# Block indices copied first in VectorE's iteration of the sorted expert blocks

## The chip, the core and the metric

The kernel runs on one core of one Trainium2 chip. The metric is device time in microseconds (us), from the first to the last instruction of one execution plus what the measurement adds around it. A profile is one execution seen by the hardware profiler: a start and a duration for each instruction of TensorE (PE; its weight loads are listed as PEld), VectorE (DVE), ScalarE (ACT), GpSimd (POOL) and for each transfer. SyncE (SP) only issues transfers.

## What is computed

Two layers, each an attention part and a feed-forward part of experts, over x of 8 x 256 tokens of 128 numbers:

```python
x = x + _L0_xattn_ref(_layernorm(x), ctx, ctx, ...)
x = x + _L0_ffn_ref(_layernorm(x), ...)      # attention, then 8 experts, 2 for each token
x = x + _L1_xattn_ref(_layernorm(x), ctx, ctx, ...)
x = x + _L1_ffn_ref(_layernorm(x), ...)      # 8 experts with a capacity, 2 for each token
```

The change lies in the experts of the first layer. There each token goes through its two best experts:

```python
hid = silu(t @ w1[e]) * (t @ w3[e])          # 128 -> 256
y_e = hid @ w2[e]                            # 256 -> 128
y   = sum over the two experts of gate * y_e
```

## The kernel before

The 4096 pairs of a token and an expert are sorted by expert into 40 blocks of 128 rows, so that one block needs one expert's weights. An expert's last block is padded, and some of the 40 are empty; which row of the table `token_rows` in HBM a padded place reads is row 0, and a padded place writes nothing. Two small tables, computed just ahead by VectorE, hold a column for each block: `from_row` (which rows to gather) and `to_row` (where the results go). `BLOCKS` is 40, `RING` is 8: block b uses buffer b mod 8 for its gathered rows (`block_in`), results (`block_y`) and the two index columns `in_from` and `out_to`.

Each engine runs the blocks through a pipeline that is written out by lags. `run_blocks` calls, in iteration b, each of an engine's stages with block b minus its lag, in the order in which they are listed. The first 8 iterations are written out, then a loop in the program runs 4 turns of 8 iterations, then 6 more are written out. In iteration b:

- GpSimd: `fetch(b)`, an indirect DMA that gathers the rows of block b by `in_from` (L627), then `send(b-6)`, an indirect DMA that scatters the results of block b-6 by `out_to` (L634).
- TensorE: loads the expert numbers of two blocks into registers (L1684), then `tokens(b-2)` (transposes the gathered rows, L1697), `turn(b-5)` (L1714), `down(b-6)` (L1723), `up(b-3)` (L1705).
- ScalarE: copies tokens(b-2) (L840) and turn(b-5) (L852) out of PSUM, and computes silu of up(b-3) (L846).
- VectorE: `hidden(b-4)` (silu times the other half, L1125), `weigh(b-6)` (the result of down times the gate, L1130), and `find(b)` (the two index columns of block b copied into their buffers, L1119).

What ties them together: fetch(b) waits for the semaphore `block_info` of find(b) and for weigh(b-8); tokens(b) waits for the gather of block b to land; weigh(b) waits for down(b); send(b) waits for weigh(b). find(b) overwrites buffers that block b-8 used, so in the loop it waits until that block's gather and scatter have landed:

```python
def find(b):
    b.wait(dve, block_loaded[b.ring], 16 * b.turn)
    b.wait(dve, block_sent[b.ring], 16 * b.turn)
    for to, table in ((in_from, from_row), (out_to, to_row)):
        dve.tensor_copy(to[b.ring][:], table[:, bass.ds(b.idx, 1)]).then_inc(F["info"], 1)
...
run_blocks(dve, (4, hidden), (6, weigh), (0, find))
...
run_blocks(pool, (0, fetch), (6, send))
...
run_blocks(pe, (3, expert_up), (6, expert_down), (2, tokens), (5, turn), (6, down), (3, up))
```

After the last scatter has landed, SyncE fetches all results back (L459), VectorE adds them to X (L1146), and the second layer's attention begins.

Of the kernel before, what the change touches and what calls it, by code (L numbers as in the profile page):

```python
# [198 lines left out]
def run_blocks(eng, *stages):  # L199

    for b in range(RING):
        for lag, what in stages:
            if b >= lag:
                what(Block(0, b - lag))
    with eng.Fori(0, BLOCKS // RING - 1) as r:
        for j in range(RING):
            for lag, what in stages:
                what(Block(r + 1, j - lag))
    for b in range(BLOCKS, BLOCKS + max(lag for lag, _ in stages)):
        for lag, what in stages:  # L210
            if b - lag < BLOCKS:
                what(Block(0, b - lag))
# [9 lines left out]
def program(nc, x, ctx_in, w_square, biases, g1, g2, w_down, w_qk, w_v, w_up, router, w1, w2, w3,  # L222
            gate_w, c_fc, c_proj, consts, rope_tables, head_masks, token_rows, block_out, out):

    with ExitStack() as stack:  # L225
# [844 lines left out]
        def experts_dve(dve, n):  # L1070
# [37 lines left out]
            dve.wait_ge(s["lg_sb"], 4)  # L1108
            gates(dve, n)
            (queues_dve if n else blocks_dve)(dve)  # L1110

        def blocks_dve(dve):
# [8 lines that stand above are left out]
            def hidden(b):  # L1121
                dve.wait_ge(F["silu"], b.idx + 1)

                b.wait(dve, F["h_turned"], b.idx - 1)
                dve.tensor_tensor(block_h[b.par], block_s[b.par], ST[b.par][:, 0, 2 * P:4 * P], ALU.mult)\  # L1125
                    .then_inc(F["hid"], 1)

            def weigh(b):
                dve.wait_ge(F["down"], b.idx + 1)
                dve.tensor_scalar(block_y[b.ring], (OT, W[2])[b.par][:, 0:P], block_in[b.ring][:, D:ROW], None, ALU.mult)\  # L1130
                    .then_inc(F["y"], 1)

            run_blocks(dve, (4, hidden), (6, weigh), (0, find))

            dve.wait_ge(merged, 4)
            add_back(dve, 0)

        def add_back(dve, n):
            for r in range(4):
                tiles = slice(4 * r, 4 * r + 4)  # L1140
                back, before_it = back_in[r]
                dve.wait_ge(back, before_it + 16 * CHOICES * (n + 1))
                for k in range(CHOICES):
                    if k:
                        dve.wait_ge(F["sum"], 4 * CHOICES * n + CHOICES * r + k)
                    dve.tensor_tensor(X[:, tiles, :], X[:, tiles, :], added[k][:, tiles, :], ALU.add).then_inc(F["sum"], 1)  # L1146
            dve.wait_ge(F["sum"], 4 * CHOICES * (n + 1))
# [720 lines left out]
```

## Time and profile before

| | |
|---|---|
| time, median of 3 runs | 945.11 us (941.88 to 945.52) |
| the profiled execution | 946.09 us, of which the span is 944.3 us |
| busy in the span | PE 686.2, PEld 488.0, DVE 541.8, ACT 381.7, POOL 310.7 us |
| the sorted blocks, 428 to 556 us of the span | PE 86.90, DVE 37.69, ACT 42.28, POOL 79.28 us busy, 40 blocks |

A row of the timeline reads: start in the span, duration, engine, line, operation, output<-inputs, and in brackets how long the engine sat idle just before and what ended that wait ("issue": nothing that the profile shows). The first gather starts at 430.94 us, the last scatter at 549.59 us. Gathers are counted from 0: the one of block b is the b-th row of L627.

### The profile page before, as it was taken

Reading aid. Unit: us, or ns where it says so; the run is one execution under the profiler, and the core shown is the slowest. Engines: PE = TensorE matmul, PEld = TensorE weight load, DVE = VectorE, ACT = ScalarE, POOL = GpSimd, SP = SyncE. Lnnn points to the kernel's source line nnn. Section 1 sums busy time; section 2 is a strip of 40 time slices with the busy share of each in tenths; the row PEclk is TensorE's granted clock in tenths of the full one; section 3 lists DMA queues with packets and bytes.
Section 4 is the critical chain, followed back from the end, with each engine's and each line's share of the span. In section 5 each row is a group of like instructions: output and inputs, shape, how many; then the busy total and the mean of one; then the engine's idle time right before and its main releaser. Section 6 shows DMA issues by size and latency. Waiting matters only on the chain. (4 is left out here: it accounts for less than half of the span.)

```text
span 944.3 us, 18212 instructions
## 1 busy us (share of the span) xinstructions
PE 686.2 (73%) x6284; PEld 488.0 (52%) x6285; DVE 541.8 (57%) x1384; ACT 381.7 (40%) x664; POOL 310.7 (33%) x407
## 2 busy tenths in 40 slices
PE   2699999937999999505777623888888864179980
PEld 2588777725777676403444312555556534047650
DVE  4777776526787864583333231788888746702113
ACT  2266556413555565202333301266665542023320
POOL 2323111022332210423767622222332001376772
PEclk9999999966999999556999965599999995569996
DMA  6800000000000000050111242000000000521115
GB/s 201 247 7 8 6 0 1 2 0 1 2 2 1 0 2 2 0 90 23 47 46 46 41 133 68 7 7 7 7 0 1 1 1 5 88 53 38 47 50 147
DMA packets 40339, 33.89 MB, mean 36 GB/s; under 512 B 4712, under 2 KB 34747, under 8 KB 40277
## 3 DMA queue, kind: packets, MB, share of 16 engines
q1 hardware_dynamic: 35156, 23.56, 9.9%
q0 software_dynamic: 5120, 9.50, 4.3%
q8 instruction: 40, 0.66, 0.3%
q14 instruction: 23, 0.18, 0.1%
HBM read 21.47 MB, written 12.62 MB: 36 GB/s over the span
## 5 line engine op out<-in xcount | busy, mean ns | idle before, releaser
L989 DVE TENSOR_REDUCE row_max<-W 128x4 f32<-128x512 f32 (+1 forms) x320 | 205.4, 684 | 74.0 <-PE W L1482 55.0
L767 ACT ACTIVATE PT<-ST 128x768 f32<-128x768 f32 (+1 forms) x192 | 161.9, 879 | 83.6 <-PE ST L1514 57.3
L1479 PE MATMUL W<-KS,QS 96*128 96x256 bf16 (+1 forms) x768 | 134.7, 270 | 24.3 <-DVE KS L981 8.3
L1479 PEld LDWEIGHTS W<-KS,QS 96*128 96x128 bf16 x768 | 73.1, 102 | 64.3 <-issue 15.7
L1510 PE MATMUL ST<-QS,KS 128*128 128x256 bf16 x384 | 101.7, 277 | 2.6 <-DVE QS L1008 2.1
L1533 PE MATMUL OT<-PT,VA 128*32 128x256 f32 (+1 forms) x1536 | 89.1, 350 | 1.0 <-ACT PT L767 1.0
L1482 PE MATMUL W<-const_b 128*128 128x128 bf16 x512 | 84.9, 227 | 0.0
L551 POOL TENSOR_TENSOR qk_s<-qk_s,qk_t 128x256 f32<-128x256 f32 (+1 forms) x16 | 15.9, 994 | 187.8 <-DVE qk_t L954 187.8
L1461 PE MATMUL W<-const_b,parts 128*96 128x128 bf16 x640 | 58.0, 239 | 12.9 <-POOL parts L571 9.0
L535 POOL TENSOR_TENSOR rstd<-var_eps,half_neg 128x2 f32<-128x2 f32 x24 | 16.9, 704 | 139.6 <-DVE var_eps L916 139.6
L757 ACT ACTIVATE KS<-W,hmask 96x1024 bf16<-96x1024 bf16 (+1 forms) x64 | 53.0, 891 | 20.5 <-PE W L1461 20.2
L1461 PEld LDWEIGHTS W<-const_b,parts 128*96 128x96 bf16 x640 | 47.4, 136 | 24.9 <-DVE row_max L989 10.9
L1533 PEld LDWEIGHTS OT<-PT,VA 128*32 128x32 f32 x1536 | 40.1, 109 | 32.3 <-issue 7.3
L1514 PE MATMUL ST<-const_b 128*128 128x128 bf16 x256 | 56.4, 220 | 0.0
L1513 PE MATMUL ST<-QS,KS 128*128 128x128 bf16 x256 | 56.4, 220 | 0.0
L1512 PE MATMUL ST<-const_b 128*128 128x128 bf16 x256 | 56.4, 220 | 0.0
L1482 PEld LDWEIGHTS W<-const_b 128*128 128x128 bf16 x512 | 52.4, 102 | 0.2
L627 POOL DMA_INDIRECT PT<-token_rows,in_from x40 | 39.0, 974 | 31.8 <-DVE out_to L1119 21.6
L706 ACT ACTIVATE xcT<-W 128x512 f32<-128x512 f32 (+1 forms) x24 | 12.6, 525 | 88.4 <-PE W L1394 62.3
L561 POOL TENSOR_TENSOR rest<-qk_s,parts 128x256 f32<-128x256 f32 (+1 forms) x48 | 28.7, 619 | 52.5 <-ACT parts L737 52.5
L634 POOL DMA_INDIRECT block_out<-PT,out_to x40 | 40.3, 1008 | 15.6 <-issue 11.6
L1705 PE MATMUL ST<-w_sb,TT 128*128 x80 | 45.2, 649 | 0.0
(247 smaller groups left out, 1410.1 us busy)
## 6 DMA issues: line engine op xcount, KB each, us to landing
token_rows<-rows SPq DMA_DIRECT2D x4, 1032.0 KB, 11.5
w_sb<-block_out SPq DMA_DIRECT2D x16, 256.0 KB, 4.2
ctx<-in_ctx SPq DMA_DIRECT2D x16, 128.0 KB, 2.2
w_sb<-in_L_ffn_w SPq DMA_DIRECT2D x2, 1024.0 KB, 7.1
cf_sb<-in_L_ffn_c_fc SPq DMA_DIRECT2D x1, 2048.0 KB, 15.2
block_out<-zero_row SPq DMA_DIRECT2D x1, 2048.0 KB, 9.1
out<-X SPq DMA_DIRECT2D x4, 256.0 KB, 2.9
const_f<-const_c SPq DMA_DIRECT2D x1, 672.5 KB, 8.1
```

The costliest lines, as they stand in the source:

```text
L757: last = act.activation(dst[:, 0:L.quad, j, :], bank, ACT.Copy, scale=hmask[0:MROW, col + j:col + j + 1])
L767: act.activation(PT[p % 4][:, :, 0:L.cols], ST[p % 2][:, :, 0:L.cols], ACT.Exp, scale=L.scale).then_inc(s["exp"], 1)
L989: dve.tensor_reduce(row_max[:, i, h:h + k], bank[:, 0:k * t].rearrange("p (h t) -> p h t", t=t), AX.X, ALU.max).then_inc(s["w_dve"], 1)
L1461: last = pe.transpose(bank[0:MROW, g * S + i * P:g * S + (i + 1) * P], parts[m.par][:, "QK".index(name), c:c + MROW], ident_b)
L1479: last = pe.matmul(bank[:, j * t:(j + 1) * t], QS[m.par][0:MROW, h // L.per_group, i * P:(i + 1) * P], KS[m.par][0:MROW, h, 0:t], start=Tr ...
L1482: last = pe.matmul(bank[:, j * t + i * P:j * t + (i + 1) * P], ident_b, masks[:, mask_of(L, i), :], start=False, stop=True)
L1510: last = pe.matmul(bank[:, 0:S], KS[b.par][:, h, 0:P], rhs, start=True, stop=not L.causal)
L1512: pe.matmul(bank[:, 0:P], ident_b, masks[:, 3 + mask_of(L, 0), :], start=False, stop=True)
L1513: pe.matmul(bank[:, S:S + P], KS[b.par][:, h, P:S], rhs[:, P:S], start=True, stop=False)
L1514: last = pe.matmul(bank[:, S:S + P], ident_b, masks[:, 3 + mask_of(L, 1), :], start=False, stop=True)
L1533: last = pe.matmul(OT[32 * g:32 * g + 32, (q // 2) * S + lo:(q // 2 + 1) * S], VA[b.par][:, j, h, :], PT[(h // 2) % 4][:, h % 2, src:src + ...
L1705: pe.matmul(ST[b.par][:, 0, :], block_xT[b.par], w13_sb[:, bass.ds(expert["up"], 1), :], start=True, stop=True)\
```

## The change

VectorE's three stages are listed in another order, so that find(b) comes first in iteration b, ahead of hidden(b-4) and weigh(b-6), instead of behind them. Nothing else differs: the same instructions, waits and buffers on every engine.

```diff
-            run_blocks(dve, (4, hidden), (6, weigh), (0, find))
+            run_blocks(dve, (0, find), (4, hidden), (6, weigh))
```

On VectorE, in the iterations that are written out ahead of the loop: the copies of block 4 (the + rows; `from_row` and `to_row` are the tables, `in_from` and `out_to` the buffers) against hidden(0), the first row that waits for ScalarE's silu:

```order
 L1119 COPY in_from<-from_row 128x1
 L1119 COPY out_to<-to_row 128x1
+L1119 COPY in_from<-from_row 128x1
+L1119 COPY out_to<-to_row 128x1
 L1125 TENSOR_TENSOR TT<-TT,ST 128x256 [waits block_silu]
 L1119 COPY in_from<-from_row 128x1
```

The copies of block 4 now stand ahead of hidden(0), those of block 5 ahead of hidden(1), and so on: each pair moves one iteration up.

On VectorE, where the program enters the loop (L205 is the loop's own branch; the ISA row of L1119 holds the wait for the scatter and the gather that used this buffer before):

```order
-L1119 COPY in_from<-from_row 128x1
-L1119 COPY out_to<-to_row 128x1
 L205 UNCONDITIONAL_BRANCH
 L205 ISA
+L1119 ISA [waits block_sent0,block_loaded0]
+L1119 COPY in_from<-from_row 128x1
+L1119 REGISTER_ALU
+L1119 COPY out_to<-to_row 128x1
+L1122 REGISTER_ALU
 L196 REGISTER_ALU [waits block_silu]
 L1125 TENSOR_TENSOR TT<-TT,ST 128x256 [waits block_h_turned]
 L1130 TENSOR_SCALAR PT<-OT,PT 128x128 [waits block_down]
```

Each find of the loop, with its wait for a scatter, now stands in front of a hidden and a weigh that stood in front of it.

## Rows read from the trace of the kernel before

**Rows 1.** Windows: one turn of the loop; stretch, length, busy (count) PE, PEld, DVE, ACT, POOL, clock, DMA share, GB/s.

```profile
470.00:492.00 22.00, 16.83 (x72) 9.10 (x72) 7.44 (x33) 8.26 (x24) 16.10 (x17) 1.00 0.18 48
```

**Rows 2.** The gathers, L627: ns, what ended GpSimd's waits (us, times), landing.

```profile
L627 POOL DMA_INDIRECT PT<-token_rows,in_from x40: 940/972/1212, 430.9 to 537.2; - x40
...
  DVE out_to L1119: 21.6, 10
  issue: 10.1, 30
...
DMA to landing us min/median/max: 2.4/2.6/3.9
```

**Rows 3.** The scatters, L634, in the same form.

```profile
L634 POOL DMA_INDIRECT block_out<-PT,out_to x40: 980/1012/1022, 446.0 to 549.6; - x40
...
DMA to landing us min/median/max: 2.1/2.3/2.9
```

**Rows 4.** Timeline of GpSimd: gathers 4, 8, 11, 13, 16, scatter 10, gathers 24, 38.

```profile
439.53 0.94 POOL L627 DMA_INDIRECT PT<-token_rows,in_from  x1 [3.62 <-DVE out_to L1119]
...
450.37 0.97 POOL L627 DMA_INDIRECT PT<-token_rows,in_from  x1 [0.77 <-issue]
...
458.15 0.97 POOL L627 DMA_INDIRECT PT<-token_rows,in_from  x1 [0.30 <-issue]
...
464.66 0.97 POOL L627 DMA_INDIRECT PT<-token_rows,in_from  x1 [1.63 <-DVE out_to L1119]
...
473.43 0.97 POOL L627 DMA_INDIRECT PT<-token_rows,in_from  x1 [1.25 <-DVE out_to L1119]
474.70 1.01 POOL L634 DMA_INDIRECT block_out<-PT,out_to  x1 [0.30 <-issue]
...
495.17 0.97 POOL L627 DMA_INDIRECT PT<-token_rows,in_from  x1 [1.24 <-DVE out_to L1119]
...
534.48 0.97 POOL L627 DMA_INDIRECT PT<-token_rows,in_from  x1 [1.19 <-DVE out_to L1119]
```

**Rows 5.** TensorE's waits ahead of L1697 from 440 to 550 us: us, times.

```profile
  DMA PT<-token_rows,in_from: 23.3, 32
```

**Rows 6.** Timeline of TensorE, L1697: blocks 4, 11, 17, 18, 34, 36, 38, 39.

```profile
442.28 0.30 PE L1697 MATMUL W<-const_f,PT 128*128 128x128 f32 x1 [0.59 <-DMA PT<-token_rows,in_from]
...
462.18 0.30 PE L1697 MATMUL W<-const_f,PT 128*128 128x128 f32 x1 [1.71 <-DMA PT<-token_rows,in_from]
...
478.78 0.30 PE L1697 MATMUL W<-const_f,PT 128*128 128x128 f32 x1 [0.57 <-DMA PT<-token_rows,in_from]
...
481.28 0.30 PE L1697 MATMUL W<-const_f,PT 128*128 128x128 f32 x1 [0.43 <-DMA PT<-token_rows,in_from]
...
525.84 0.30 PE L1697 MATMUL W<-const_f,PT 128*128 128x128 f32 x1 [1.59 <-DMA PT<-token_rows,in_from]
...
532.00 0.30 PE L1697 MATMUL W<-const_f,PT 128*128 128x128 f32 x1 [1.41 <-DMA PT<-token_rows,in_from]
...
538.16 0.30 PE L1697 MATMUL W<-const_f,PT 128*128 128x128 f32 x1 [1.39 <-DMA PT<-token_rows,in_from]
...
540.83 0.30 PE L1697 MATMUL W<-const_f,PT 128*128 128x128 f32 x1 [0.64 <-DMA PT<-token_rows,in_from]
```

**Rows 7.** Timeline of VectorE: weigh(10), a copy of block 16, hidden(13), a copy of block 17.

```profile
472.02 0.35 DVE L1130 TENSOR_SCALAR PT<-OT,PT 128x128 f32<-128x128 f32 x1 [1.58 <-PE OT L1723]
...
472.41 0.15 DVE L1119 COPY out_to<-to_row 128x1 int32 x1
...
473.46 0.42 DVE L1125 TENSOR_TENSOR TT<-TT,ST 128x256 f32<-128x256 f32 x1 [0.89 <-ACT TT L846]
...
474.96 0.14 DVE L1119 COPY out_to<-to_row 128x1 int32 x1
```

**Rows 8.** TensorE's register loads of expert numbers, L1684, in ns.

```profile
L1684 PEldq TENSOR_LOAD <-block_ei x80: 295/303/493, 433.9 to 546.5; - x80
```

**Rows 9.** Timeline behind the last scatter: SyncE fetches the results back.

```profile
551.79 5.91 SPq L459 DMA_DIRECT2D w_sb<-block_out  x8
```

## The prediction

> **What bounds the kernel now.** I read the blocks' loop first, by windows: in 22 us TensorE is busy 16.83 us, at a granted clock of 1.00 (2.4 GHz), and GpSimd 16.10 us [rows 1]. Neither is full, so the pace is set by who waits for whom. GpSimd's own rows say most of it: a gather takes 0.97 us, a scatter 1.01 us, and 0.30 us lie between any two [rows 4], 2.59 us for a block. Of 40 gathers 30 follow at GpSimd's own pace; 10 wait for VectorE's index copies, 21.6 us in all [rows 2], the first of these ahead of all blocks.
>
> TensorE's first work in an iteration is to transpose gathered rows. Where they lie ready longest it sits idle 0.43 us ahead of it (block 18 [rows 6]), and that it needs for itself: two register loads of 0.303 us [rows 8] stand on its sequencer between the last matmul of an iteration and this transpose. The profile names the gather for 32 of its waits, 23.3 us [rows 5]. For blocks 11, 34, 36 and 38 they are 1.71, 1.59, 1.41 and 1.39 us; for ordinary ones little over the 0.43 (block 17: 0.57) [rows 6]. The four gathers are slow: block 11 is issued at 458.15 [rows 4] and used at 462.18 [rows 6], 4.03 us later, block 38 at 534.48 and 538.16, 3.68 us, where the median landing is 2.6 us [rows 2]. Padded places all read row 0, and the last six blocks are the ones that can be empty; that this is the reason is my reading, the delay is the rows'.
>
> A slow gather hurts twice. It holds TensorE in iteration b+2, hence down(b-4), hence weigh(b-4), and behind weigh stands find(b+2): gather 13 starts 1.63 us late behind gather 11, gather 38 1.19 us late behind 36 [rows 4]. So in the tail the gathers feed a loop: gather, TensorE two iterations on, weigh, find, next gather. The same loop catches GpSimd where the program's loop starts over (gathers 16 and 24, 1.25 and 1.24 us).
>
> **The change, part by part.** Nothing is added or removed: the 80 copies of 0.14 to 0.15 us [rows 7] keep their count and their waits. What moves is find(b): from behind weigh(b-6) to behind weigh(b-7), one iteration (about 2.6 us) up, as far as its own wait for the scatter of block b-8 lets it.
>
> That wait, first. Say the scatter of block b-8 starts at s. GpSimd then does a gather and a scatter and comes to gather b at s + 1.31 + 1.27 + 1.31 = s + 3.89 (each with its 0.30). Through VectorE: landing at s + 2.3 [rows 3], two copies at most 0.30 us, and 0.87 us from the end of a copy (472.41 + 0.15 [rows 7]) to a gather that waited for it (473.43 [rows 4]): s + 3.47. So find(b) is in time by 0.42 us, and VectorE no longer holds GpSimd. With the longest landing, 2.9 us, it would be 0.18 us late.
>
> Behind find, VectorE's queue now holds hidden(b-4) and weigh(b-6). Hidden(13) is ready at 473.46 [rows 7], 2.55 us ahead of where gather 17 follows scatter 10 (474.70 + 1.01 + 0.30 [rows 4]), that is at s + 1.34; find ends about s + 2.6 and can delay it by 1.3 us. Turn(13) wants it one iteration before block 17's transpose at 478.78 [rows 6], near 476.3: some 2.4 us to spare. Weigh(10) ends at 472.37 [rows 7] and its scatter starts at 474.70, 2.33 us later, less 0.87 us of signal: 1.4 us to spare. Where that cover is gone, the excess is paid on each of 32 looped blocks.
>
> Where the time comes from, on TensorE's path:
> - *Ramp.* Gather 4 waits 3.62 us for copies behind hidden(0) [rows 4]; after the change it follows gather 3 at once. TensorE's wait for it is 0.59 us [rows 6]. I take 0.5 us, as the row names nothing else; bounds 0 and 0.6. GpSimd gains more: gather 8 is at 450.37 [rows 4] because find(8) stands behind weigh(2); behind weigh(1) GpSimd's own order decides, and I estimate 448.6 from its durations, a lead of 1.8 us.
> - *Slow gathers.* Their waits over 0.43 us are 1.28 + 1.16 + 0.98 + 0.96 = 4.4 us. The lead covers most of the 1.1 to 1.4 us by which they land late. For block 11: its gather at 448.6 + 3 x 2.59 = 456.4, usable 4.03 us later at 460.4; TensorE could be there at 462.18 - 1.28 - 0.5 (ramp) - 0.4 (ordinary waits) = 460.0, so 0.4 us remain. I take 4.0 us; bounds 2.0 (half exposed) and 4.4.
> - *Ordinary iterations.* Of the 23.3 us, 6.1 us are the four slow ones; 17.2 us over 28 waits are 5.2 us more than 28 x 0.43. Part of that is TensorE's own, where its loop starts over; between neighbours within a turn (blocks 17 and 18) it is 0.14 us. I count 19 ordinary ones at 0.1 us: 1.9 us; bounds 0 and 5.2. GpSimd lets this through: its 2.59 us are more than the 2.50 us from block 17 to 18 [rows 6], but a turn of 8 blocks takes 21.74 us now (473.43 to 495.17) and GpSimd needs 20.7 us, plus at most 0.47 us for its branch (0.77 less 0.30, gather 8 [rows 4]).
>
> The sum is 0.5 + 4.0 + 1.9 = 6.4 us. From block 39's transpose (540.83 [rows 6]) on the drain is the same work, and behind the last scatter one chain leads on: the results come back from 551.79 [rows 9], and the second layer starts from them. So the gain reaches the end whole: 946.09 - 6.4 = 939.7 us for the profiled execution. That one lies 1.0 us above the median of the runs; on the median it is 945.11 - 6.4 = 938.7 us.
>
> **Rivals.**
> - *The small waits are TensorE's own.* Then the ordinary 1.9 us stay: 945.1 - 4.5 = 940.6 us. For it: they are not much over the 0.43 us of register loads. Against: the spread between neighbours, 0.57 and 0.43 [rows 6].
> - *GpSimd keeps no lead.* If its branch, or scatters that land late, eat the 0.42 us of room, GpSimd paces the loop as now and the slow gathers stay more than half exposed: 0.5 + 1.5 = 2.0 us, 943.1 us. For it: the room is small. Against: 2.3 us is the median landing.
> - *A new wait in front of VectorE's work (slower).* If find's wait for the scatter becomes the loop, two blocks cost landing + 0.30 + 0.87 + 1.27 us. At 2.3 us that is 4.74 us, 2.37 us per block, under 2.59. It sets the pace from a landing of 2.74 us on, and from 3.14 us it has eaten the gain (0.2 us on 32 blocks). At 3.4 us it is 2.92 us per block, 32 x 0.33 = 10.6 us against 6.4: 949.3 us. Against: no scatter takes over 2.9 us [rows 3].
> - *Copies that hold up GpSimd (slower).* If GpSimd could not work while VectorE copies, and the new place put the copies on GpSimd's instructions where they missed them before, each block would cost up to 0.30 us more, 40 x 0.30 = 12 us less 6.4: 950.7 us. Against: a copy at 474.96 [rows 7] lies inside the scatter of 474.70 to 475.71 already [rows 4], and all 40 scatters take 0.980 to 1.022 us [rows 3]. The Trainium skill (SBUF — State Buffer, "SBUF: two separate sides") says that a VectorE operation in a mode that uses both ports locks GpSimd out, so that it can't write DMA descriptors; by that rule such a copy might stretch a scatter, and for copies of this size the trace does not agree: 1.01 us with a copy inside, 1.012 the median.
>
> **How the numbers follow.** The forecast has 0.60, the first rival 0.18, the second 0.10, the new wait 0.05, the copies 0.02, and 0.05 is left for what I don't see. The likeliest is 938.7 us. The bounds of the terms give gains of 2.0 to 10.2 us, 934.9 to 943.1 us, the upper one with all of TensorE's own branch in it; and the median of three runs can lie 1 to 2 us off, as theirs spread over 3.6 us. Range: 936.0 to 943.4 us. About 0.5%, 4.7 us, is what a measurement of this kernel can tell from no change: faster by more means under 940.4. The forecast lies there in 9 of 10 cases, the first rival in 4 of 10: 0.54 + 0.07, and 0.03 of the unseen, 0.64. Slower: the two last rivals and 0.01, 0.08. Within: 0.28.
>
> **What would show it.** In the profile after: hardly a gather behind the first waits for VectorE's copies; gather 8 near 448.6 us, gathers 2.6 us apart within a turn, gather 38 some 6 us before 534.48; TensorE's waits ahead of L1697 near 0.43 us, those of blocks 34, 36 and 38 gone, block 11's below 1 us; hidden up to 1.3 us behind its silu with nobody waiting for it; the return of the results near 545.4 us. I am wrong if gathers wait for copies that wait for scatters, if TensorE waits for hidden, if gathers or scatters take longer to land when they are closer together, or if the gain is there at the return of the results and the second layer loses it.

## The result: 935.05 us, faster than the range allowed

| | before | changed |
|---|---|---|
| median (lowest to highest), 7 runs each | 944.86 us (941.84 to 945.62) | 935.05 us (933.66 to 939.42) |
| ratio of the times, 95% interval | | 0.9905 (0.989 to 0.9921) |
| profiled execution: time, span, mean clock | 946.09, 944.3 us, 0.864 | 933.66, 931.8 us, 0.871 |
| expert blocks' stage: first gather to first fetch of results | 120.86 us | 113.54 us |
| span outside this stage | 823.42 us | 818.24 us |

The forecast was 938.7 us, the range 936.0 to 943.4 us. The sign came as forecast, and the stage gained its time in the way that was forecast; the median lies 0.95 us below the range. In this pair of profiles the stage gained 7.3 us, where the sum said 6.4 us; the rest of the 12.5 us between the two spans lies outside it.

**The profile after.** The windows of one turn of the loop (columns as in [rows 1]):

```profile
464.00:486.00 22.00, 16.93 (x73) 9.21 (x73) 8.37 (x35) 8.27 (x24) 16.82 (x18) 1.00 0.18 48
```

GpSimd does 18 transfers in 22 us where it did 17 [rows 1]. Its gathers, L627:

```profile
L627 POOL DMA_INDIRECT PT<-token_rows,in_from x40: 941/973/1212, 428.0 to 526.9; - x40
...
  DVE out_to L1119: 10.2, 3
  issue: 6.7, 22
  DVE PT L1130: 5.4, 15
...
DMA to landing us min/median/max: 2.5/2.6/3.6
```

and its scatters, L634, with who waits for them:

```profile
L634 POOL DMA_INDIRECT block_out<-PT,out_to x40: 981/1012/1020, 440.8 to 539.3; - x40
...
  DVE in_from L1119: 37.2, 32
DMA to landing us min/median/max: 2.1/2.3/3.8
```

The profile puts only 3 waits of gathers down to copies, all of them in the first eight (10 did [rows 2]; gather 13, below, is a fourth); the 15 that the profile puts down to weigh wait 0.36 us on average, little over GpSimd's own 0.30. The 32 waits for scatters are those of find, now VectorE's. The timeline of GpSimd, gathers 4, 5, 6, 8, 38 and 39:

```profile
433.24 0.94 POOL L627 DMA_INDIRECT PT<-token_rows,in_from  x1 [0.30 <-issue]
436.45 0.94 POOL L627 DMA_INDIRECT PT<-token_rows,in_from  x1 [2.27 <-DVE out_to L1119]
438.38 0.94 POOL L627 DMA_INDIRECT PT<-token_rows,in_from  x1 [0.98 <-DVE out_to L1119]
...
444.69 0.97 POOL L627 DMA_INDIRECT PT<-token_rows,in_from  x1 [0.30 <-DVE PT L1130]
...
524.25 0.97 POOL L627 DMA_INDIRECT PT<-token_rows,in_from  x1 [0.30 <-issue]
...
526.85 0.97 POOL L627 DMA_INDIRECT PT<-token_rows,in_from  x1 [0.30 <-issue]
```

This execution reached its first gather 2.98 us earlier (427.96 for 430.94), in code that both kernels share. With that taken out, gather 8 moved 2.7 us up and gather 38 7.3 us against [rows 4]. TensorE's waits ahead of L1697 from 440 to 545 us, then the timeline of blocks 4, 6, 11, 34, 36, 38 and 39:

```profile
  issue: 60.2, 61
  DMA PT<-token_rows,in_from: 4.5, 8
```

```profile
438.53 0.27 PE L1697 MATMUL W<-const_f,PT 128*128 128x128 f32 x1
...
442.69 0.30 PE L1697 MATMUL W<-const_f,PT 128*128 128x128 f32 x1 [0.73 <-issue]
...
456.05 0.30 PE L1697 MATMUL W<-const_f,PT 128*128 128x128 f32 x1 [0.40 <-issue]
...
517.63 0.30 PE L1697 MATMUL W<-const_f,PT 128*128 128x128 f32 x1 [0.42 <-DMA PT<-token_rows,in_from]
...
522.73 0.30 PE L1697 MATMUL W<-const_f,PT 128*128 128x128 f32 x1 [0.49 <-DMA PT<-token_rows,in_from]
...
528.00 0.30 PE L1697 MATMUL W<-const_f,PT 128*128 128x128 f32 x1 [0.57 <-DMA PT<-token_rows,in_from]
530.52 0.30 PE L1697 MATMUL W<-const_f,PT 128*128 128x128 f32 x1 [0.51 <-DMA PT<-token_rows,in_from]
```

The waits for gathers fell from 23.3 us [rows 5] to 4.5 us. Block 11 waits 0.40 us where it waited 1.71, blocks 34, 36 and 38 0.42 to 0.57 where they waited 1.39 to 1.59 [rows 6]. VectorE in one iteration of the loop (find's two copies, hidden, weigh), and the return of the results on SyncE's queue:

```profile
480.31 0.15 DVE L1119 COPY in_from<-from_row 128x1 int32 x1 [1.14 <-DMA block_out<-PT,out_to]
480.42 0.15 DVE L1119 COPY out_to<-to_row 128x1 int32 x1
480.52 0.42 DVE L1125 TENSOR_TENSOR TT<-TT,ST 128x256 f32<-128x256 f32 x1
481.40 0.35 DVE L1130 TENSOR_SCALAR PT<-OT,PT 128x128 f32<-128x128 f32 x1 [0.46 <-PE OT L1723]
```

```profile
541.49 4.93 SPq L459 DMA_DIRECT2D w_sb<-block_out  x7
```

Find waits 1.14 us for a scatter, and hidden follows it at once; weigh still waits 0.46 us for TensorE behind it, so in an ordinary iteration the new wait lies in slack. One block is different. The scatter of block 5, issued at 453.75, takes 3.5 us to land, and find(13) waits 2.5 us for it, the longest of find's 32 waits. Gather 13 needs find(13)'s copies, so GpSimd waits 1.15 us ahead of it, of which 0.30 is its own (the first row below; the profile names weigh, but the weigh that gather 13 needs, block 5's, was done before that scatter). TensorE waits no longer than usual ahead of block 13 (the second row), since the lead covers the delay:

```profile
458.51 0.97 POOL L627 DMA_INDIRECT PT<-token_rows,in_from  x1 [1.15 <-DVE PT L1130]
```

```profile
461.19 0.30 PE L1697 MATMUL W<-const_f,PT 128*128 128x128 f32 x1 [0.41 <-DMA PT<-token_rows,in_from]
```

The results come back at 541.49 us, 10.3 us earlier than [rows 9], 2.98 of it from ahead of the stage.

**Where the stage's time went.** Starts of TensorE's transposes, counted from the first gather, means over three profiles of either kernel (the two above and the repeats e1, e15, e11 and e12 below):

| up to | before | changed | gained so far | step of the prediction |
|---|---|---|---|---|
| block 6 | 16.35 | 14.78 | 1.6 | ramp: 0.5 |
| block 10 | 27.16 | 25.50 | 1.7 | ordinary |
| block 13 | 35.82 | 33.39 | 2.4 | slow gather near block 11 |
| block 33 | 90.77 | 87.34 | 3.4 | ordinary |
| block 39 | 109.60 | 102.74 | 6.9 | slow gathers 34, 36, 38 |
| fetch of results | 120.56 | 113.71 | 6.85 | drain: 0 |

Ramp 1.6, slow gathers 0.8 + 3.4 = 4.2 (forecast 4.0), ordinary 0.1 + 1.0 = 1.1 (forecast 1.9): 6.9 us against the forecast sum of 6.4 us. The rows split the stage by place, so the 3.4 us hold the ordinary blocks between 34 and 39 as well, and the 0.8 us are a mean over profiles of before of which one (e11) had no slow gather near block 11.

### The profile page after: what moved, and what is told of

The parts are those of the page before. It is cut to its first block and busy times, and to the rows that moved or that the text cites. A ratio compares the mean times of both kernels' runs of the same rounds, so it can differ in the third digit from the quotient of the medians.

```text
span 931.8 us, 18212 instructions
## 1 busy us (share of the span) xinstructions
PE 679.7 (73%) x6284; PEld 482.7 (52%) x6285; DVE 544.8 (58%) x1384; ACT 380.8 (41%) x664; POOL 310.7 (33%) x407
## 5 line engine op out<-in xcount | busy, mean ns | idle before, releaser
L627 POOL DMA_INDIRECT PT<-token_rows,in_from x40 | 39.0, 975 | 22.4 <-DVE out_to L1119 10.2
L634 POOL DMA_INDIRECT block_out<-PT,out_to x40 | 40.3, 1008 | 17.6 <-issue 10.9
L1705 PE MATMUL ST<-w_sb,TT 128*128 x80 | 45.3, 650 | 0.0
```

The source lines that it names most:

```text
L1705: pe.matmul(ST[b.par][:, 0, :], block_xT[b.par], w13_sb[:, bass.ds(expert["up"], 1), :], start=True, stop=True)\
```

## The experiments

Theory A: the gain is made inside the stage, by the lead that GpSimd gets there; what the first pair of profiles differs by beyond it (5.2 us of 12.5) is what executions of the same code differ by. Its rival: the change also shortens what lies outside it. Within the stage, theories about the ramp, the slow gathers and what paces the loop afterwards are tested apart. The expectations of e1 to e6 count the stage from the first index copy, 1.14 us ahead of the first gather; the table gives both. "8 to 39" is the time between the starts of gathers 8 and 39, GpSimd's own pace.

| run | median us | ratio (95%) | stage from copy | from gather | outside (from gather) | 8 to 39 |
|---|---|---|---|---|---|---|
| before | 944.86 | | 122.00 | 120.86 | 823.42 | 86.78 |
| changed | 935.05 | 0.9905 (0.989 to 0.9921) | 114.68 | 113.54 | 818.24 | 82.16 |
| e1 changed again | 936.96 | 0.9926 (0.9905 to 0.9946) | 114.83 | 113.69 | 824.28 | 82.42 |
| e2 ramp only | 943.06 | 0.9993 (0.9979 to 1.0007) | 120.78 | 119.64 | 819.62 | 87.48 |
| e3 loop only | 939.8 | 0.9951 (0.9936 to 0.9967) | 117.39 | 116.24 | 822.69 | 82.82 |
| e4 between | 938.93 | 0.9952 (0.9934 to 0.997) | 116.59 | 115.44 | 821.11 | 83.39 |
| e5 before, spread | 940.24 | 0.9962 (0.9945 to 0.998) | 118.70 | 117.56 | 820.09 | 84.87 |
| e6 changed, spread | 937.16 | 0.9921 (0.9904 to 0.9937) | 114.04 | 112.89 | 820.28 | 82.54 |
| e7 no copies | 935.05 | 0.9906 (0.9889 to 0.9924) | | 113.74 | 818.83 | 82.04 |
| e8 TensorE flat | 938.19 | 0.9925 (0.9909 to 0.9941) | | 113.22 | 823.62 | 82.53 |
| e9 both | 935.76 | 0.9909 (0.9892 to 0.9925) | | 111.59 | 817.33 | 80.43 |
| e10 both, spread | 936.03 | 0.9916 (0.9893 to 0.9938) | | 110.16 | 822.81 | 80.42 |
| e11 before again | 942.7 (one) | | 120.91 | 119.76 | 821.13 | 86.01 |
| e12 before, third | 946.34 (one) | | 122.20 | 121.06 | 823.47 | 87.14 |
| e13 block 4 only | 943.93 (one) | | | 120.43 | 821.69 | 87.03 |
| e14 blocks 4 and 5 | 946.4 (one) | | | 120.46 | 824.13 | 87.50 |
| e15 changed, third | 935.35 (one) | | 115.05 | 113.91 | 819.63 | 83.30 |

### The same kernels again: e1, e15, e11, e12

No edit; e1 and e15 are the changed kernel, e11 and e12 the one before.

> The changed kernel once more. The stage of the blocks, from the first index copy (L1119) to the first fetch of the results (L459), took 122.00 us before and 114.68 us after, 7.3 us less; the two profiles differ by another 5.2 us outside it (2.98 us ahead of the stage, the rest behind). Theory A, that only the stage is changed and the rest is what executions differ by: the stage again 114 to 115.5 us, and what lies outside it anywhere between the two profiles' values (817.1 and 822.3 us), so a ratio of 0.990 to 0.993. Rival, that the change also shortens what follows: the outside again near 817 us, a ratio of 0.988 or less.

> The changed kernel a third time, for its profile. From the first gather to the first fetch of the results it took 113.54 and 113.69 us, the kernel before 120.86, 119.76 and 121.06. Theory A, that the change takes an event of about 1.2 us that comes in some executions (a fetch of instructions while a gather lands) out of the path as well, so that the changed stage varies less: 113.2 to 114.0 us. Rival: the changed stage varies as the one before does, by 1 us or more from the other two.

> The kernel before once more, for its profile alone. Over nine profiles what lies outside the stage (the span less the time from the first gather to the first fetch of the results) was 818.2 to 824.3 us, whatever the kernel, with 823.4 in the only one of the kernel before. Theory A, that this is what executions differ by: the stage 120.5 to 121.3 us, and the outside anywhere from 818 to 824.5 us. Rival, that the changed order also shortens the rest: above 822.5 us again.

> The kernel before a third time, as the run ahead of it. Theory A: the stage within 0.4 us of the other profiles of this kernel, the outside different from them by 1 us or more. Rival: the outside above 822.5 us in all three.

The changed kernel's stage repeats within 0.4 us. Outside it e1 took 824.28 us against 818.24, more than any profile of before, so the 5.2 us of the first pair can't be counted as a gain of the change; A's band for it was itself too narrow. Windows of two executions of the same code, first the changed kernel's first profile, then e1's (clock 1.00 is 2.4 GHz, 0.50 is 1.2 GHz):

```profile
45.00:50.00 5.00, 4.83 (x62) 4.36 (x62) 4.13 (x11) 4.16 (x7) 0.70 (x1) 1.00 0.09 26
...
230.00:235.00 5.00, 4.02 (x34) 2.65 (x34) 4.29 (x15) 2.64 (x6) 0.15 (x1) 0.99 0.00 0
235.00:240.00 5.00, 4.16 (x56) 3.40 (x60) 4.57 (x13) 3.94 (x8) 3.90 (x10) 1.00 0.01 3
```

```profile
45.00:50.00 5.00, 5.00 (x43) 4.95 (x44) 3.85 (x12) 2.64 (x4) 0.00 (x0) 0.64 0.10 26
...
230.00:235.00 5.00, 4.37 (x23) 2.49 (x21) 4.28 (x14) 0.78 (x3) 0.00 (x0) 0.50 0.00 0
235.00:240.00 5.00, 5.00 (x39) 4.52 (x40) 2.94 (x13) 4.74 (x9) 1.93 (x5) 0.53 0.00 0
```

The first has the full clock back at 45 and at 230 us; e1 is still at a mean of 0.64 and of 0.50 to 0.53 there, with TensorE busy 4.4 to 5.0 of 5 us. In the 5 us ahead of each place TensorE was busy 4.09 and 4.85 us in the first, 4.43 and 4.56 us in e1. e1's first gather is 3.0 us later (431.0 for 428.0). Over all 17 profiles the time outside the stage goes with the mean granted clock (correlation -0.79), and so does the time of 53 timed executions of the kernel before (-0.70, 2.2 us for 0.01 of clock; 1.6 to 2.9 us in the three larger groups of runs). Both are correlations: why one execution gets the clock later than another was not tried.

e11 missed its band: counted from the first gather its stage is 0.7 us shorter than expected, and none of its blocks near the 11th waits long. The next part shows why. e12 missed both of its bands: its stage is 1.3 us longer than e11's, and its outside (823.47 us) is that of before's first profile. The rival of e11 and e12, an outside above 822.5 us whenever the old order runs, is out by e11's 821.13 us.

### The slow gathers: e5 and e6

In `find_rows`, padded places read rows 1 to 128 instead of all reading row 0; what they compute is dropped as before. e5 has this on the kernel before, e6 on the changed one.

```diff
-            then(dve.tensor_copy(from_row[:], row_no[:]))
+            if n == 0:
+                then(dve.tensor_scalar(no_row[:], row_1[:], 0.0, lane_no, ALU.is_equal, ALU.mult))
+                then(dve.tensor_tensor(no_row[:], no_row[:], row_no[:], ALU.add))
+                then(dve.tensor_copy(from_row[:], no_row[:]))
+            else:
+                then(dve.tensor_copy(from_row[:], row_no[:]))
```

> The kernel before, in which padded places of a block read 128 different rows of the table (rows 1 to 128, by partition) instead of all reading row 0; their results are dropped as before. Two small VectorE instructions are added ahead of the stage. Theory A, that many reads of one row make gathers 11 and 34 to 39 slow: no gather takes over 2.9 us to land, the waits of 1.4 to 1.7 us are gone, and the stage (first index copy to first fetch of the results, 122.00 us) takes 117 to 118.5 us. Rival, that they are slow for another reason (their place in the stage, other traffic): landings up to 3.6 us stay and the stage takes 121.5 us or more.

> The same in the changed kernel. Theory A, that the change already hides the slow gathers: the stage stays at 114 to 115 us (114.68 and 114.83). Rival, that they still cost time: 113.3 us or less.

The transposes of blocks 34, 36 and 38 in e5 (L1702 is L1697 here), and its landings:

```profile
523.08 0.30 PE L1702 MATMUL W<-const_f,PT 128*128 128x128 f32 x1 [0.64 <-DMA PT<-token_rows,in_from]
...
528.13 0.30 PE L1702 MATMUL W<-const_f,PT 128*128 128x128 f32 x1 [0.46 <-DMA PT<-token_rows,in_from]
...
533.47 0.30 PE L1702 MATMUL W<-const_f,PT 128*128 128x128 f32 x1 [0.54 <-DMA PT<-token_rows,in_from]
```

```profile
DMA to landing us min/median/max: 2.4/2.5/3.9
```

Their waits of 1.39 to 1.59 us [rows 6] are gone, and the gathers of blocks 34 to 39, which took 3.5 to 3.6 us to land in before, take 2.4 to 2.6 us: many reads of one row are what made these gathers slow. e5's stage is 3.3 us shorter than before's in the same count, 0.2 us above A's band and 2.8 below the rival's. On top of the change the spreading brings only 0.8 us (e6, 112.89 for 113.71): the lead had already covered it. But A's "no gather takes over 2.9 us" failed: a landing of 3.9 us stays in e5, and it is block 11's, with a wait of 1.73 us. (Gather 3 takes 3.5 us too, as in before, where TensorE doesn't wait for it.) The DMA queues of the kernel before from 459.5 to 461.2 us, while gather 11 of 458.15 lands (packets, MB, share of 16 engines):

```profile
q0 software_dynamic: 46, 0.13, 26.1%
q8 instruction: 1, 0.02, 4.6%
```

- The gather of block 11, which lands 3.6 to 4.5 us after its start, in before, e2, e3, e5, e13 and e14.
- The scatter of block 5, which lands 3.0 to 4.1 us after its start (the median is 2.3), in the three profiles of the changed kernel, in e12 and in e3, e4 and e6 to e10 (e3 has both). Where there is a find, find(13) waits for this scatter. In e12 (packet at 460.13, landing 3.7 us) gather 13 therefore starts late, though it lands in its usual time, and TensorE waits 1.57 us ahead of block 13:

```profile
463.82 0.97 POOL L627 DMA_INDIRECT PT<-token_rows,in_from  x1 [1.35 <-DVE out_to L1119]
```

- Neither, in e11 (packet at 457.69): the scatter lands after 2.8 us, and blocks 9 to 13 wait at most 0.67 us.

So before's stage varies by 1.3 us and the changed one's by 0.4: in its three profiles GpSimd waits 1.15 to 1.74 us ahead of gather 13, and with the lead TensorE waits only 0.41 to 0.71 us ahead of block 13. That the packet is the cause rests on these coincidences; no run moved it, and the delay is not its length (in e3 gather 11 lands 1.9 us late with a packet of 0.96 us). On the changed kernel's page that queue has 40 packets with 0.66 MB, about 16.5 KB each. The Trainium skill (Runtime: NRT & Kernel Launch, "Instruction fetch mechanics") says that instructions are refilled in blocks of 16 KiB by DMA, and the size in the trace agrees. Which engine's fetch it is stays open.

### One part alone: e2, e3, e4

e2 moves find only in the iterations written out ahead of the loop (blocks 0 to 7), e3 only in the loop; e4 puts it between hidden and weigh. The argument `ramp` is the order in the iterations ahead of the loop. These edits, and those of e13 and e14, are shown against the kernel before.

```diff
-            run_blocks(dve, (4, hidden), (6, weigh), (0, find))
+            run_blocks(dve, (4, hidden), (6, weigh), (0, find), ramp=((0, find), (4, hidden), (6, weigh)))
```

```diff
+            run_blocks(dve, (0, find), (4, hidden), (6, weigh), ramp=((4, hidden), (6, weigh), (0, find)))
```

```diff
+            run_blocks(dve, (4, hidden), (0, find), (6, weigh))
```

> The index copies go first only in the 8 iterations written out ahead of the loop; in the loop they stand last, as before. Theory A (the ramp is worth the 1.8 us seen at block 6 and the loop the rest): the stage takes 120 to 121 us, and the slow gathers 11, 34, 36, 38 hold TensorE as before. Rival (the lead won in the ramp is what covers the slow gathers): the stage takes 117 us or less.

> The index copies go first only in the loop; in the 8 iterations ahead of it they stand last, as before. Theory A: the stage takes 116 to 117.5 us; the waits for gathers 34, 36 and 38 are gone, block 11 waits at most 0.5 us over its 0.43, blocks 4 to 6 start as late as before. Rival (without the ramp's lead GpSimd keeps no lead): the stage takes 119 us or more, with the slow gathers half exposed.

> The index copies stand between hidden and weigh. Theory A, that weigh (the end of TensorE's iteration) is what held them: in the loop as good as first, the stage 114.5 to 116.5 us, of which up to 1.5 us lost in the ramp, where gather 4 still stands behind hidden(0). Rival, that hidden held them: the stage 119 us or more.

Against the mean of before's three (120.56) the ramp alone gives 0.9 us, the loop alone 4.3, both 6.85: by one profile each, about 1.6 us come only together. The 0.9 us are less than the 1.3 us by which before's own stage varies, and the timed runs of e2 can't tell it from before either (0.9979 to 1.0007). The row of e3 that shows where the 1.6 us are is block 11's:

```profile
461.35 0.45 PE L1697 MATMUL W<-const_f,PT 128*128 128x128 f32 x1 [2.11 <-DMA PT<-token_rows,in_from]
```

Without the lead from the ramp, e3 waits 2.11 us there, 1.68 over the 0.43, where A had allowed 0.5 over it; the instruction packet met both gather 11 and the scatter of block 5. And e2's lead is lost again by the old order in the loop (87.48 us for gathers 8 to 39, as before). e4 shows what held find back: getting past weigh alone brings 5.1 of the 6.85 us. Its stage, 0.1 us above A's band, loses 1.3 us to the changed kernel up to block 6 and 0.5 us from there to block 39.

### The ramp: e13 and e14

Only the copies of block 4 (e13), or of 4 and 5 (e14), stand first in their iteration; `early` names these iterations.

```diff
+            run_blocks(dve, (4, hidden), (6, weigh), (0, find), early=(4,))
```

```diff
+            run_blocks(dve, (4, hidden), (6, weigh), (0, find), early=(4, 5))
```

> The kernel before with one pair of copies moved: those of block 4 ahead of hidden(0). In the ramp-only kernel the transposes of blocks 4, 5 and 6 came 0.6, 1.3 and 1.7 us earlier than before (counted from the first gather; mean of three profiles of before 11.14, 13.46 and 16.35). Theory A, that each of gathers 4, 5 and 6 was just in time, so that the first of them alone gains little: block 4 at 10.4 to 10.7 us, block 5 at 12.9 to 13.4, block 6 at 16.0 to 16.4. Rival, that TensorE's wait for block 4 alone puts back everything behind it: block 5 at 12.2 to 12.5 us and block 6 at 15.4 or less.

> The copies of blocks 4 and 5 moved ahead of hidden(0) and hidden(1), all others as before. Theory A: block 4 at 10.4 to 10.7 us, block 5 at 12.0 to 12.5, block 6 still held by its own gather, at 15.7 to 16.3. Rival: block 6 at 15.0 us or less, as with all of the ramp moved.

From the first gather, blocks 4, 5 and 6 are at 11.34, 13.66 and 16.51 us in the first profile of before, at 10.44, 13.08 and 15.84 in e13, at 10.15, 12.01 and 15.18 in e14, at 10.53, 12.16 and 14.59 in e2. The transpose of block 6 in e14:

```profile
445.67 0.30 PE L1697 MATMUL W<-const_f,PT 128*128 128x128 f32 x1 [1.15 <-DMA PT<-token_rows,in_from]
```

Part of what comes earlier is waited for again at the next gather that was not moved, here gather 6. The rival, that block 4's wait alone holds the ramp, is out by e13: block 5 came at 13.08 us where it allowed 12.2 to 12.5, block 6 at 15.84 where it allowed 15.4. e14 decides less: its block 6 lies 0.2 us above the rival's 15.0 and 0.5 us below A's band, and the row above is what speaks for A. A's bands were also too high by 0.2 us for block 6 of e13 and by 0.25 us for block 4 of e14. Neither run shortens the whole stage (120.43 and 120.46 us), as the old order in the loop gives the lead back. Gather 6 and the transpose of block 6 in the kernel before:

```profile
444.74 0.94 POOL L627 DMA_INDIRECT PT<-token_rows,in_from  x1 [2.34 <-DVE out_to L1119]
```

```profile
447.45 0.30 PE L1697 MATMUL W<-const_f,PT 128*128 128x128 f32 x1 [0.83 <-DMA PT<-token_rows,in_from]
```

The gather starts 13.80 us after the first one and is used 2.71 us later, just as it lands; after the change it starts 10.42 us after (438.38), and the profile names no gather ahead of block 6. TensorE sits idle there for 0.73 us all the same (the row of 442.69), so this wait gained little: by the means of three profiles the transposes of blocks 4, 5 and 6 come 0.9, 1.4 and 1.6 us earlier.

### What paces the loop now: e7 to e10

The edits are to the changed kernel. e7 takes find away: GpSimd, its loop written out, reads the index columns straight from the tables, and find's wait for the scatter that used a result buffer moves to weigh. e8 writes out TensorE's loop instead, e9 does both, e10 adds the spread rows to e9.

```diff
-                                        bass.IndirectOffsetOnAxis(ap=in_from[b.ring][:], axis=0))\
+                                        bass.IndirectOffsetOnAxis(ap=from_row[:, b.idx:b.idx + 1], axis=0))\
...
-            run_blocks(pool, (0, fetch), (6, send))
+            run_blocks_flat(pool, (0, fetch), (6, send))
...
             def weigh(b):
+                b.wait(dve, block_sent[b.ring], 16 * b.turn)
                 dve.wait_ge(F["down"], b.idx + 1)
...
-            run_blocks(dve, (0, find), (4, hidden), (6, weigh))
+            run_blocks(dve, (4, hidden), (6, weigh))
```

```diff
-            run_blocks(pe, (3, expert_up), (6, expert_down), (2, tokens), (5, turn), (6, down), (3, up))
+            run_blocks_flat(pe, (3, expert_up), (6, expert_down), (2, tokens), (5, turn), (6, down), (3, up))
```

> The changed kernel without index copies: GpSimd's iterations are all written out, so that gathers and scatters read their column of the tables themselves; VectorE's wait for the scatter that used a result buffer moves to weigh. Theory A, that behind the change TensorE's own sequence sets the pace and VectorE no longer holds GpSimd: from the first gather to the first fetch of the results (120.85 us before, 113.53 after) 112.5 to 113.8 us, with TensorE's idle time ahead of L1697 as after. Rival, that find's wait for scatters (37.2 us of VectorE's time after) still costs: 111.5 us or less.

> The changed kernel, TensorE's iterations of the blocks all written out instead of looped. Theory A, that TensorE's sequence paces the changed kernel: blocks no longer pay 3.1, 2.9 and 2.7 us where a turn starts over, and GpSimd's 2.59 us per block takes over; from gather 8 to gather 39 80.3 to 81.2 us (82.2 after), from the first gather to the first fetch of the results 111.5 to 112.8 us. Rival, that GpSimd or VectorE pace it: 113.3 us or more, nothing gained.

> Both of the last two edits together: no index copies (GpSimd's iterations written out, it reads the tables itself) and TensorE's iterations of the blocks written out. Theory A, that the changed kernel is held by two nearly equal paces, TensorE's with its loop and GpSimd's 2.59 us per block with its own loop and VectorE's signals, so that each edit alone gains nothing: from gather 8 to gather 39 80.3 to 81.0 us (82.2 after, 82.0 and 82.5 with one edit), from the first gather to the first fetch of the results 110.8 to 112.2 us. Rival, that a third thing holds it (the landing of scatters in front of weigh, or of gathers): 113 us or more.

> The same, and the padded places read 128 different rows instead of row 0 (their results are dropped as before). Theory A: the drain behind the last gather starts 1.0 us earlier, as its landing falls from 3.66 to 2.6 us, and blocks 34 to 39 no longer hold a TensorE that is at its floor: 109.5 to 111.2 us from the first gather to the first fetch of the results. Rival, that TensorE reaches the last blocks no earlier than their slow gathers land: the same as without it within 0.4 us.

e7 gains nothing over the changed kernel (113.74 for 113.71). Its gather 13 is no longer late (0.30 us behind the scatter ahead of it), and its transpose of block 13 comes no earlier (33.22 us after the first gather, 33.23 in the changed kernel's first profile): what find and its copies still hold up there costs the stage nothing. e8 went the rival's way. Its waits ahead of the transpose (L1705) from 436 to 542 us:

```profile
  issue: 52.1, 42
  DMA PT<-token_rows,in_from: 20.2, 30
```

TensorE lost its own pause at the loop's start and now waits for gathers 30 times: GpSimd takes as long from gather 8 to 39 as in the changed kernel (82.53 us for 82.16). In e9, which frees both, gathers 8 to 39 take 80.43 us, 31 times 2.59 us, GpSimd's own time for a gather and a scatter (whether GpSimd's branch or the copies held it in e8 is not separated); e10 has the same pace and brings 1.4 us more, as block 39's gather is no longer slow (its transpose is 99.13 us after the first gather, 100.57 in e9). By stage e10 is the best version, 3.6 us below the changed kernel, but its ratio (0.9916) and e9's (0.9909) can't be told from the changed kernel's (0.9905 and 0.9926): the spread outside the stage is larger.

**Over all timed runs.** Gain by ratio, less the gain of the stage against 120.56 us, for the changed kernel, e1 and e2 to e10: +2.0, +0.1, -0.2, +0.3, -0.6, +0.6, -0.2, +2.1, -0.2, -0.4, -2.5 us, a mean of +0.1. Three of them (+2.0, +2.1 and -2.5) have 95% intervals that exclude zero, in both directions, so groups of runs differ by some 2 us for a reason that the runs don't show. They show no gain outside the stage that comes each time. For the changed kernel itself, 14 executions have a mean of 936.2 us and 53 of before 944.6, 8.4 us apart with an uncertainty of 1.1 (1.96 standard errors); the mean clock was 0.0024 higher, worth some 0.5 us if the 2.2 us for 0.01 are taken as its price. What is left, 7.9 us, lies 1.0 us above the stage's 6.85, just within the uncertainty.

## Why the prediction was wrong

- **What bounds the kernel, and the mechanism: right.** Find stood behind weigh; ahead of it GpSimd keeps a lead, and the slow gathers land inside that lead.
- **Slow gathers, 4.0 us: right in size** (4.2), in part by luck. The reading that padded places cause them holds for 34, 36 and 38 (e5); for block 11 it fell: its delay stays with the padding spread, comes with an instruction packet, and only in some executions.
- **Ramp, 0.5 us: this is the term of the sum that failed**; it measured 1.6 us. The prediction took the wait ahead of block 4 for the whole ramp, as "the row names nothing else", and so set the upper bound at 0.6. But gathers 4, 5 and 6 are late in a row: block 4 alone comes 0.9 us earlier, block 5 1.4 and block 6 1.6, and with fewer of the three copies moved (e13, e14) block 6 gains 0.5 and 1.2 us. Block 6's row already named its gather with 0.83 us. The waits in the rows still don't add up to the gain, as 0.73 us of idle time stay ahead of block 6.
- **Ordinary iterations, 1.9 us: too large** (1.1). The 5.2 us from which it was cut held the ramp's two waits as well, as the window began at 440 us. The two errors nearly cancel, and that the sum came within 0.5 us is luck to that extent.
- **The new wait and the copies.** Find waits 1.2 us on average (37.2 us in 32 waits) and 2.5 us at most, where 1.3 was forecast; TensorE waits for hidden once, for 0.4 us. That "no scatter takes over 2.9 us" did not hold (3.8 us), but single scatters land late and the median stays at 2.3 us, so the wait did not become the loop. Scatters occupy GpSimd for 1.012 us as before. Both slower rivals are out. So is the first, that the small waits are TensorE's own, though only half: 1.1 of 1.9 us came. GpSimd keeps its lead but for gather 13, against the second.
- **The range failed with it.** Of the 3.65 us between forecast and result only 0.5 belong to the terms of the sum. That "the gain reaches the end whole" held on average (+0.1 us in eleven groups of runs). That "the median of three runs can lie 1 to 2 us off" was taken from three runs. Outside the stage the profiles differ by 7 us (817.3 to 824.3 us in 17 of them, and by 6.0 us in three of the changed kernel). Its medians, 935.05 and 936.96, lie 1.9 us apart. To this spread the account puts the rest; what makes one group of runs faster than another stays open. The lower end should have had the full bounds of the terms, 934.9, which the text worked out and then cut off at 936.0.
- **Signs.** Gather 8 was forecast near 448.6 and came at 447.7 in before's count, gather 38 some 6 us earlier and came 7.3 us earlier; the return of the results, 545.4, came at 544.5 so counted.

## What to carry to other kernels

Where several early transfers wait in a row, the gain of moving them is set by the last of them that stays late, so read the waits of all of them, and give each wait to one term. A lead in front of a shared resource is worth more than the waits it removes: it also covers delays that come only in some executions, like the one that comes here with a fetch of instructions. For a gain under 1%, compare the stage's own duration in repeated profiles, and take the range's width from how far repeated executions lie apart where the change does nothing.

## What the runs showed of the hardware

- A gather whose padded places all read one row lands some 1.0 us later than the usual 2.6 us (3.5 to 3.6 us for blocks 34 to 39 of before); with the places spread over 128 rows these gathers land after 2.4 to 2.6 us (e5, e10).
- One packet of instructions of about 16.5 KB holds a DMA engine for 0.96 to 1.54 us. In 16 of 17 profiles a gather or a scatter in flight with the packet between 455 and 461 us landed 0.7 to 1.9 us later than the median; in e11 none was over 2.9 us.
- The time at which TensorE gets its full clock (2.4 GHz, from 1.2) back differs between executions of the same code (at 230 us in the changed kernel's first profile, after 235 us in e1). The time of a whole execution goes with the mean granted clock, by 2.2 us for 0.01 over 53 executions of the kernel before.
- TensorE's looped sequence and GpSimd's need nearly the same time for 8 blocks: taking away TensorE's pause at the loop's start alone (e8) brings 0.5 us, taking away GpSimd's loop and its waits for the copies as well 2.1 us (e9).
